# Part of the next batch's projections, its decays and the feed-forward products moved, and two softmax tiles split between VectorE and Pool

### What is the reference?

```python
x = layernorm(x + attn(x))          # gated delta rule, 3 Householder steps a token
x = layernorm(x + xattn(x, ctx))    # 16 heads of 16, 77 context rows
x = layernorm(x + ffn(x))

def attn(x):        # per head: q, k, v are 128 wide, convolved over 4 tokens, silu; q, k of norm 1
    q, k, v = short_conv(x @ Wq), short_conv(x @ Wk), short_conv(x @ Wv)    # k, v: three a token
    beta = 2 * sigmoid(x @ Wb); g = -exp(A_log) * softplus(x @ Wa + dt_bias)
    for each token t:
        S = S * exp(g[t])
        for i in range(3):
            S = S + beta[t, i] * outer(k[t, i], v[t, i] - k[t, i] @ S)
        o[t] = q[t] @ S
    return (rmsnorm(o) * silu(x @ Wg)) @ Wo

def xattn(x, ctx):
    qk = Q @ K.T                    # Q, K, V: linear layers of x and ctx
    feats = [mean of scores, mean of row maxima, variance of softmax(scores)]     # scores = qk / 4
    t = exp(clip(net(feats)))       # one temperature a head, a net with two hidden layers of 64
    return (softmax(qk / (2 * t)) @ V) @ Wo.T + bo

def ffn(x):
    h = x @ W1 + b1                 # 256 -> 1024
    h = h + coef * sin(theta + 0.1 * h)       # coef, theta: one number a column
    return relu(h) @ W2 + b2
```

### Which lines change?

- x is loaded a second time already transposed (a second input holds it so) right after the last projection product that reads the old one, so the transposes and their copy go. The small gate products (`start`) are made ahead of step 6.
- The last chunk step (c = 7) also makes banks 2 and 3 of part 0 of the next batch, with their convolutions; banks 0 and 1 follow after both output projections and the context's key and value products, which now come after these projections.
- The decays of b + 1 (tables and their exponentials) move from behind the feed-forward layer to between part 2 and part 3, into banks 0 to 3.
- Of the second token tile, Pool makes three softmax products in place of VectorE: the subtraction of the maximum, the product with the inverse temperature, and that with the inverse sum.
- The second feed-forward product is spread: quarter 0 and quarters 1, 2 in step -3, quarter 3 in step -2, in banks 7 and 6. The activation of quarters 2 and 3 and the last layer norm are put between VectorE's instructions of steps -3 and -2. The gate's four banks are made one place later in step -2.

```diff
-        FFN_BANKS = (3, 0, 1, 2)
-        FIRST_STEP, LATER_STEPS = (-SLOTS,), range(1 - SLOTS, CH)
+        FFN_BANKS = (2, 3, 0, 1)
+        FIRST_STEPS, LATER_STEPS = (-SLOTS, 1 - SLOTS), range(2 - SLOTS, CH)
         GATE_BANKS = (4, 3, 6, 7)
-        SEG_BANKS = (5, 4, 6, 7)
+        SEG_BANKS = (0, 1, 2, 3)
+        X3_BANKS = (7, 6)
         EARLY = PARTS - 1
         FIRST, ROUND = 16 * (PARTS // 2), 16 * (STREAM // 2)
...
+            load_turned(0)
             load_weights(0)
             load_weights(1)
             load_x(0, x_tok[:], "res_in")
                 used = PARTS * BANKS * b
                 sp.wait_ge(s["proj_ps"], used + BANKS * (PARTS - 1))
                 load_weights(0)
+
+                sp.wait_ge(s["proj_ps"], used + BANKS * PARTS)
+                load_turned(b + 1)
                 sp.wait_ge(s["o_ps"], CH * b + CH - SLOTS + 1)
                 load_weights(1)
-
-                sp.wait_ge(s["o_ps"], CH * b + CH)
-                load_x(b + 1, x_new, "x_in")
-
...
+            def tail_scores(b):
+                pool.wait_ge(s["stat_v"], 2 * b + 2)
+                pool.tensor_tensor(qk[:, half(1), :], qk[:, half(1), :], stat[:, 0, half(1)].unsqueeze(2).to_broadcast([P, XH, SK]),
+                                   ALU.subtract).then_inc(s["d_p"], 1)
+
+            def tail_weights(b):
+                pool.wait_ge(s["it_v"], b + 1)
+                pool.tensor_tensor(qk[:, half(1), :], qk[:, half(1), :], inv_t[:].unsqueeze(2).to_broadcast([P, XH, SK]), ALU.mult).then_inc(s["d2_p"], 1)
+                pool.wait_ge(s["rinv_v"], 2 * b + 2)
+                pool.tensor_tensor(ex[:, half(1), :], ex[:, half(1), :], r_1[:, half(1)].unsqueeze(2).to_broadcast([P, XH, SK]), ALU.mult).then_inc(s["exn_p"], 1)
+
             def tail_norm(b):
...
             def between(b, more):
+                if more:
+                    part(b + 1, 0)
                 tail_out(b)
                 if more:
                     start(b + 1)
-                    for n in range(EARLY - 1):
+                    part(b + 1, 1)
+                tail_scores(b)
+                if more:
+                    part(b + 1, 2)
+                tail_weights(b)
+                if more:
+                    for n in range(3, EARLY - 1):
                         part(b + 1, n)
                 tail_norm(b)
                 if more:
                     part(b + 1, EARLY - 1)
-                    chunks(b + 1, FIRST_STEP, lambda: norm_root(b, 2))
+                    chunks(b + 1, FIRST_STEPS, lambda: norm_root(b, 2))
                 else:
                     norm_root(b, 2)
...
                         ins.then_inc(s["kx_a"], 1)
+                    if last and more:
+                        start_beta(b + 1)
                     if state and stage:
                         act.wait_ge(s["st_ps"], 2 * it + 2)
-                    if stage and q > 0:
+                    if stage and q > 1:
                         stage_kq(b, q, (0, 1))
                     if state:
                         y_out(0)
                     if front:
                         power(0)
-                        if c == 1 - SLOTS:
-                            gate_out(b, 0)
                     if stage and q > 0:
                         stage_kq(b, q, (2, 3))
                     if front:
                         power(1)
                         if c == 1 - SLOTS:
-                            gate_out(b, 1)
+                            gate_out(b, 0)
                     if state:
                         y_out(1)
-                    if last:
-                        context_turned()
+                    if last and more:
+                        start_zabs(b + 1)
                     if back:
...
                     if back:
                         vn_out(0)
                     if state:
                         scaled_outputs()
+                    if last and more:
+                        part(b + 1, 0, banks=(2, 3))
                     if last:
+                        context_turned()
                         keys_out()
                     if back:
                         vn_out(1)
                     if stage:
+                        if c == -SLOTS:
+                            act.wait_ge(s["conv_v"], (PARTS - 1) * b + PARTS)
+                            act.wait_ge(s["add_p"], ADDS * (PARTS - 1) * (b + 1))
+                            stage_v(0)
                         blocks(q)
+                        if c == -SLOTS:
+                            stage_kq(b, 1, (0, 1))
                     if back:
                         outer_block(0, 2, 3, "r02_ps", "rf_a")
                     if back and front:
                         stage_v(m)
                     if stage:
                         first_turned(q)
...
+                start_log(b + 1)
+                part(b + 1, 0, mid=lambda: tail_x1(b), banks=(0, 1))
                 tail_queries(b)
                 part(b + 1, 1)
                 tail_scores(b)
                 part(b + 1, 2, late=lambda: tail_net(b))
+                decays(b + 1)
                 tail_weights(b)
...
-                    conv_done((PARTS - 1) * b + EARLY - 1, SEG_BANKS[q] - 4)
+                    if SEG_BANKS[q] == 3:
+                        pe.wait_ge(s["gsum_a"], 2 * b + 2)
+                        pe.wait_ge(s["beta_s_a"], b + 1)
                     MM(bank[SEG_BANKS[q]][0:L, :], cst["after"][:], gtab[:, 16 * q:16 * q + 16, :], start=True, stop=True).then_inc(s["eseg_ps"], 1)
...
                         y(1)
                     if last:
+                        outputs()
+                        if more:
+                            part(b + 1, 0, banks=(2, 3))
+                        context_rows()
+                        outputs_turned()
                         project_out(b, 0)
-                        context_rows()
+                        project_out(b, 1, more)
+                        keys_and_values()
                     if state and not last:
                         outer(0)
                     if front:
                         powers(1)
                         if c == 1 - SLOTS:
-                            part(b, EARLY, banks=(1,))
+                            part(b, EARLY, banks=(0,))
                     if stage:
-                        if c == -SLOTS and mid:
-                            mid(0, 1)
                         dots(q, 0)
-                        if c == -SLOTS and mid:
-                            mid(2)
                     if back:
                         across()
                     if stage:
                         if c == -SLOTS:
-                            pe.wait_ge(s["eseg_a"], 4 * b + 1)
+                            conv_done(b, EARLY - 1, 1)
                         norms_k(q)
                         norms_q(q)
+                        if c == -SLOTS and mid:
+                            mid(0)
                     if front:
                         powers(2)
                         if c == 1 - SLOTS:
-                            part(b, EARLY, banks=(2,))
+                            part(b, EARLY, banks=(1,))
                     if state and not last:
                         outer(1)
-                    if state:
+                    if state and not last:
                         outputs()
-                    if last:
-                        keys_and_values()
                     if back:
                         next_blocks()
+                        if c == -1:
+                            pe.wait_ge(s["raw_a"], PARTS * BANKS * b + PARTS * BANKS)
                         values(0)
                     if front:
                         powers(3)
                         if c == 1 - SLOTS:
-                            part(b, EARLY, banks=(3,))
+                            part(b, EARLY, banks=(2,))
                     if back:
                         values(1)
                     if stage:
+                        dots(q, 1)
                         if c == -SLOTS and mid:
-                            mid(3)
-                        dots(q, 1)
+                            mid(1, 2)
                     if back:
                         keys(1)
                         last_block()
                     if front:
                         powers(4)
-                    if state:
+                        if c == 1 - SLOTS:
+                            part(b, EARLY, banks=(3,))
+                    if state and not last:
                         outputs_turned()
                     if back:
                         from_state(0)
                         from_state(1)
                 for c in steps:
+                    if c == CH - 2 and more:
+                        start(b + 1)
                     if c == -SLOTS:
                         if mid:
-                            pe.wait_ge(s["hid_a"], 4 * b)
+                            pe.wait_ge(s["hid_a"], 4 * b - 3)
+                    if c == 1 - SLOTS and mid:
```

(106 more changed lines are left out.)

179 lines of the change are left out of this document (101 added, 78 removed).

### Where does the old version spend its time?

How to read it: one execution, slowest core, us unless ns; L and a number is a source line. 1 busy time by engine, 2 the same in 40 slices (tenths; PEclk the granted TensorE clock), 3 DMA queues, 4 the chain that set the end, 5 groups by cost and what they waited for, 6 DMA issues and landing times.

```text
span 4650.6 us, 168739 instructions
## 1 busy us (share of the span) xinstructions
PE 4120.3 (89%) x67680; PEld 3541.6 (76%) x67680; DVE 3302.3 (71%) x9272; ACT 2858.1 (61%) x7669; POOL 2071.9 (45%) x2135
## 2 busy tenths in 40 slices
PE   6988989889898898988889888898988989889896
PEld 5877868777787777877778677786877868778685
DVE  5777767767678676777766767678676777766774
ACT  5665656656566565666655666566665666656664
POOL 3635435354353534535344363453634436354360
PEclk9898989989898898988989888898898989989897
DMA  3021110201102011020110201102011020110200
GB/s 121 4 67 34 34 68 13 67 26 42 60 13 76 17 42 60 16 73 17 50 52 15 75 15 50 52 15 75 15 50 52 16 86 4 59 42 24 69 5 20
DMA packets 42274, 196.60 MB, mean 42 GB/s; under 512 B 5744, under 2 KB 20352, under 8 KB 20864
## 3 DMA queue, kind: packets, MB, share of 16 engines
q1 hardware_dynamic: 41472, 185.50, 11.9%
HBM read 181.29 MB, written 4.19 MB: 40 GB/s over the span
## 4 chain that ended last, share of the span: by engine, by line
PE 70%; issue 10%; ACT 8%; DVE 7%; POOL 3%; DMA 1%; SPq 0%; POOLq 0%; DVEq 0%; ACTq 0%
PE bank L871 14%; PE bank L1043 6%; PE bank L950 5%; PE bank L1051 5%; PE bank L1090 5%; PE bank L984 5%; PE bank L1072 3%; PE bank L1268 3%; PE bank L1082 2%; PE bank L902 2%; ACT state_all L520 2%; DVE co L1406 2%; PE bank L1063 2%; PE bank L1023 2%; PE bank L932 2%
## 5 line engine op out<-in xcount | busy, mean ns | idle before, releaser
L871 PE MATMUL bank<-xT,w_part 128*128 128x256 f32 x4096 | 1037.9, 413 | 7.4 <-issue 2.5
L871 PEld LDWEIGHTS bank<-xT,w_part 128*128 128x128 f32 x4096 | 836.4, 208 | 154.2 <-DVE co L1406 15.2
L1406 DVE SCALAR_TENSOR_TENSOR co<-bank,conv_w,co 128x253 f32<-128x253 f32 (+2 forms) x2016 | 795.9, 470 | 42.9 <-ACT co L508 42.9
L508 ACT ACTIVATE co<-bank,conv_w 128x256 f32<-128x256 f32 x896 | 364.9, 482 | 252.2 <-PE bank L871 251.8
L332 POOL TENSOR_TENSOR state_all<-state_all 128x512 f32<-128x512 f32 x112 | 142.0, 1268 | 754.0 <-ACT state_all L520 754.0
L984 PE MATMUL bank<-desk 32*32 32x64 f16 (+1 forms) x15360 | 269.7, 188 | 158.5 <-ACT desk L576 102.7
L1490 DVE STREAM_TRANSPOSE desk<-desk 96x256 f16<-96x256 f16 x512 | 223.3, 436 | 228.8 <-ACT desk L587 221.6
L984 PEld LDWEIGHTS bank<-desk 32*32 32x32 f16 x15360 | 194.6, 94 | 242.2 <-issue 209.7
L587 ACT ACTIVATE desk<-bank 96x256 f16<-96x256 f32 x512 | 192.7, 376 | 300.0 <-PE bank L984 296.7
L400 POOL TENSOR_TENSOR r_and_v<-space,c_ones 32x256 f32<-32x256 f32 x384 | 276.8, 721 | 102.4 <-PE bank L1043 74.3
L370 POOL TENSOR_TENSOR space<-c_eye_b,space 96x256 f32<-96x256 f32 x128 | 93.0, 726 | 514.6 <-DVE space L1498 514.6
(11 more groups left out here) (248 smaller groups left out, 10228.6 us busy)
## 6 DMA issues: line engine op xcount, KB each, us to landing
w_part<-in_w_parts SPq DMA_DIRECT2D x160, 1024.0 KB, 4.9
state_all<-in_x SPq DMA_DIRECT2D x16, 256.0 KB, 2.8
x_tok<-in_x SPq DMA_DIRECT2D x16, 256.0 KB, 2.7
out_x<-x SPq DMA_DIRECT2D x16, 256.0 KB, 2.2
ctx_sb<-in_ctx SPq DMA_DIRECT2D x16, 77.0 KB
w_o<-in_w_o SPq DMA_DIRECT2D x1, 1024.0 KB, 5.0
xwq<-in_xwq SPq DMA_DIRECT2D x1, 512.0 KB, 6.3
xwk<-in_xwk SPq DMA_DIRECT2D x1, 512.0 KB, 6.1
```

The source lines that it names most:

```text
L508: ins = A(co[:, i, :], src[:, j, :], ACT.Copy, scale=conv_w[:, i, CONV - 1:CONV])
L871: ins = MM(bank[GATE_BANKS[q] if n == EARLY else 4 + q][:, T * j:T * j + T], w_part[e][:, k, o:o + DH], xT[:, k, :], start=(k == 0), stop= ...
L1406: v.scalar_tensor_tensor(o, src[:, j, 0:T - late_by], conv_w[:, tile, k:k + 1], o, ALU.mult, ALU.add).then_inc(s["tap_v"], 1)
```

### How long did it take before?

| what | value |
|---|---|
| time, median of 3 runs (lowest, highest) | 4650.26 us (4649.38, 4656.36) |
| the profiled execution | 4652.36 us, its span 4650.6 us |
| mean granted TensorE clock | 0.901 |
| TensorE products busy | 4120.3 us (89%) |
| VectorE busy | 3302.3 us (71%) |
| ScalarE busy | 2858.1 us (61%) |
| Pool busy | 2071.9 us (45%) |
| chain that ended last | PE 70%, issue 10%, ACT 8%, DVE 7%, POOL 3%, DMA 1% |

### What happened to the run time?

Change in run time: -1.6%.

The changed kernel takes 4579.04 us (median of 4 runs, 4577.31 to 4581.12), against 4653.31 us for the kernel before in the same session: ratio 0.9838, 95% interval 0.9821 to 0.9856. That is 74 us less, 5.0 us at each of the 15 boundaries, a third of the 14.5 us forecast.

The account below looks back on a forecast made before the run. No single engine was taken to bound the boundary: VectorE paces the attention, then TensorE waits for decays and feed-forward tail. 3 + 4 + 7.5 = 14.5 us, times 15 = 218 us; 4650 - 218 = 4432 us, range 4370 to 4530.

Parts of the forecast that it names:

- Head: Start of the boundary: x's load and transposes and the small gate products leave the path, half of part 0 begun early; 3 us.
- Attention: Attention interleaved with convolutions: VectorE sets the pace and is spared 6.6 us; with Pool slower, 4 us is kept.
- The six convolution products: Attention stretch: six taps of one bank, a third of 7.07 us, move into the last chunk step; 2.4 us.
- its 6.6 us: Attention: work leaving VectorE, 4.2 us of softmax products plus 2.4 us of convolution taps.
- Pool's cost: Attention: each softmax product takes Pool 2.3 us, scaled from 1.89 us for 1024 elements, on the path once or twice.
- Decays: Feed-forward tail: decays made earlier, counted with the later norm in the 9 us gained; no cost named for their new place.
- End: Feed-forward tail: 9 us gained by earlier decays and later norm, less 1.5 us for longer vector work in the second step.
- The two stretches of 5.81 and 7.43 us: End of the boundary: read as TensorE's chain of decay tables, feed-forward products and layer norm; 9 of 13 us counted.
- The way to a slower kernel that the forecast named: Tighter in-order queues, VectorE waits and Pool delaying its convolution sums lose 2 us a boundary: 4680 us; chance of slower 0.06.

### Why was the prediction wrong?

It had the direction, but not the size: 4432 us was forecast (4370 to 4530), 4579 us measured, 5.0 us gained at each of 15 boundaries between batches and not 14.5. The times within a boundary below are means of 13, cut at TensorE's products: part n is one of the eight projection parts of the next batch, x2 the output of the cross-attention behind its layer norm, the net the small network that gives the temperatures.

**Main cause.** The gain comes from the end of the boundary, above all from the second feed-forward product, the last activations and the last layer norm, which were spread over the next two chunk steps: with these alone put back the kernel took 4686.37 us (ratio to the kernel before 1.0062, against 0.9838 for the changed one), which makes them worth 2.3%, about 7 us a boundary, with the decays early. A large part was lost again because the decays were moved into the attention: with the decays alone put back behind the feed-forward layer it took 4539.31 us (ratio 0.9733), about 1% or 3 us a boundary less than the changed kernel. The trace shows how: in their new place they take TensorE 9.3 us in a row in the chain that ended last, all at a granted clock of 0.50, and part 3 starts 8.3 us later than before (63.6 us after the last chunk step's first state product, and not 55.3). The transposes of x2 come 5.6 us later than with the decays put back; the end wins 4.0 us of that by their absence, and the steps behind it lose 1.3 us more.

Point by point:

- **Head, 3 us forecast.** The load and transposes of x left the path and half of part 0 was begun in the last step: part 1 starts 2.1 us earlier. But the small gate products were counted as gone, and they only moved: ahead of chunk step 6 they take TensorE 1.0 us (14.6 to 15.6 us between the first state products of steps 5 and 6). The head is worth 1.1 us.
- **Attention, 4 us forecast, since VectorE was said to set the pace.** This step failed. In the kernel before, VectorE was busy for 60.87 of 74.10 us of this stretch, and TensorE for 63.06 at a mean granted clock of 0.86. Two runs show that VectorE's work is not what sets the time: in the kernel before, 6.7 us less of VectorE's convolution a batch brought 1.5 us (4635.98 us, ratio 0.9951); and with the three softmax products back on VectorE the changed kernel did not get slower but took 4567.07 us (ratio 0.9783). With the decays put back too it was 4527.27 us (0.9722), and from part 1 to the transposes of x2 it needs 75.3 us, where the kernel before needs 75.2, although VectorE has 2 us more to do there. That TensorE and the hand-overs between the engines set the time instead is read from the traces and was not tested alone. The six convolution products that the forecast also took off this stretch, 2.4 of its 6.6 us, were hardly in it: in the kernel before they end 0.9 us after part 1 starts, and from part 1 to x2 VectorE makes 99 such products after the change and 95 before.
- **Pool's cost, estimated 2.3 us a product.** The duration was right for two of the three (2.25 us); the third, started with VectorE's product on the other tile, takes 3.50 us. With the decays late, the three on Pool make this stretch 1.0 us longer than on VectorE.
- **Decays, counted as removed from the end and costing nothing in the middle.** This step failed, and it is the largest miss. The sum had no term for their 9.3 us on TensorE in the new place, and gave no reason for that. TensorE does wait in this stretch, but for the statistics and inside the net; the decays were put behind the net, where its work was ready. Measured: from part 1 to x2 6.6 us longer than before in place of 4 us shorter, 5.5 of it by the decays and 1.0 by Pool's products.
- **End, 7.5 us forecast.** Larger than forecast, and for reasons that are in part others: from the transposes of x2 to step -1 it is 11.0 us shorter (51.9 to 40.9). 3.5 of it come up to the end of the first feed-forward product, also with the feed-forward part or the decays put back. There ScalarE now copies the transposed x2 ahead of six of its convolution products and not behind them: TensorE waits 0.9 us for it and not 3.0, and the mean granted clock is 1.00 and not 0.88. The forecast had no term for this, and it was not put back alone. The two stretches of 5.81 and 7.43 us from which the forecast took its 9 us were waits of Pool: TensorE was busy for all of the first and for 4.11 us of the second. So the 9 us had no basis in these stretches, and that the end won as much and more is luck, as far as the size goes. The decays' absence does shorten the end, by 4.0 us from the first feed-forward product to the first power of step -2 (20.9 with them late, 16.9 with them early), but not for nothing, as said above.
- **Rest.** 1.6 us are given back in the chunk steps, the 1.0 us of the gate products among them.

2.1 - 6.6 + 11.0 - 1.6 = 4.9 us, the measured gain to 0.1 us. The way to a slower kernel that the forecast named, Pool's and VectorE's work colliding and longer waits in the two first steps, was partly there: VectorE's feed-forward time grew by 69 us over the run beside Pool, 4.6 us a boundary (see the last section), and TensorE waits 3.6 us a boundary for the activations, though the spreading gained more.

How much of the decays' cost is their length at full clock and how much the half clock was not separated by a run; the traces give 7.1 us for the four large products there and 3.8 us in the kernel before. What the spreading is worth with the decays late stays open: the kernel with both put back took 4688.52 us, but TensorE waits 5.3 us a boundary in it for the decays' exponentials, which neither the kernel before nor the changed one does.

### What carries over to other kernels?

Work moved "to where the engine waits" costs nothing only if it is issued before that wait: look in the chain for what is ready ahead of it in the engine's fixed order, and put a price on the moved work in its new place, at the clock granted there. Ask of an idle stretch in the chain whose wait it is before counting it as TensorE's. An engine that is busy for 80% of a stretch need not set its pace: shorten its work alone before paying to unload it. When several moves are made at once, put each back alone: here one was worth 7 us a boundary, one cost 3, one brought nothing, and 3.5 came with a small reordering that nobody had counted.

### What did the runs show of the hardware?

VectorE and Pool hold each other up in some pairs of instructions and not in others. VectorE's feed-forward products and roundings (four lines) take 183.5 us in the kernel before, 215.9 us with the decays put back, and 252.6 us in the changed kernel, for the same 320 instructions; the longest of the 128 products with `coef` takes 3.06 us for a median of 0.47. In the changed kernel all 75 of these 320 that ran beside a Pool instruction took longer than any of their kind that did not. The 771 convolution products that ran beside Pool, with one operand in a PSUM bank, did not: their median is 0.47 us beside Pool and without it, and none took over 0.49 us. In the kernel before, 30 of the products with `coef` ran beside a Pool product, and none took over 0.49 us; there it was Pool's product that took longer, 2.20 us for 1.89, in all 15 cases. The line over the changed kernel's run (minimum, median, maximum in ns):

```profile
L1786 DVE SCALAR_TENSOR_TENSOR desk<-desk,coef x128: 469/475/3056, 369.3 to 4566.1; 128x256 f32<-128x256 f32 x128
```

and for Pool's product that starts with VectorE's, in all 16 batches:

```profile
L466 POOL TENSOR_TENSOR desk<-desk,inv_t x16: 3502/3502/3504, 313.4 to 4527.5; 128x1232 f32<-128x1232 f32 x16
```

3.50 us is near 1.44 + 2.25 = 3.69 us: Pool's product seems to run only when VectorE's is through. The Trainium skill says so ("SBUF — State Buffer", the section on the two separate sides of SBUF): the port pair that the two engines share is "an exclusive lock, not a bandwidth split", taken also by a VectorE operation with two SBUF inputs. These numbers agree, within 0.2 us.

TensorE's clock fell to half in stretches with waits, and the work that came first behind them ran at half clock, wholly or at first, though it kept the engine busy. In the changed kernel all of the decays, 9.3 us of products in 9.59 us, ran at 1.2 GHz (granted clock 0.50), at each of 13 boundaries, and the part behind them at a mean of 0.77. In the kernel before, the same part came first behind the same waits and took 9.7 us at 0.76, and the decays' four large products, later, took 3.8 us at 0.98. The Trainium skill ("TensorE: Matmul & The Clock Gate", Part 1, "What's actually happening") says that a monitor sets the clock by how busy the engine has been recently; that agrees with the 21.11 busy us of 29.90 ahead of this stretch.
